# The chunks of the count matrix spread over three slots fewer of the relation stage

### Which function is being tuned?

```python
def _L1_gnn_ref(x, norm, weight, w_comp, h_bias, loop_weight, src, dst, etypes):
    a = w_comp[etypes]
    z = x[src]
    msg = a[:, 0:1] * (z @ weight[0])
    for b in range(1, num_bases):                 # 8 bases
        msg = msg + a[:, b:b + 1] * (z @ weight[b])
    msg = msg * norm
    agg = jax.ops.segment_sum(msg, dst, num_segments=num_nodes)
    return jax.nn.relu(agg + h_bias + x @ loop_weight)

x = _layernorm(x + _L0_gnn_ref(...))
x = _layernorm(x + _L1_gnn_ref(x, ..., src, dst, edge_type_64))
x = _layernorm(x + _L2_gnn_ref(x, edge_index, ...))   # its second half uses the counts
x = _layernorm(x + _L3_gnn_ref(x, edge_index, ...))   # uses the counts, as planes
```

### What does the change do?

The last argument of the spread is changed: the chunks go to slots 8 to 180 where they went to slots 8 to 183. Nine slots take two chunks where six did; the rest take one. The slots for preparing the edge tables follow from `slot_of` and move with it. SyncE's loop issues a block's stores in the first group behind the block's last chunk, so the order of issues moves as well.

```diff
     NC = NB * NCHUNK
-    slot_of = [SLOT0 + c * (NSL - SLOT0 - 2) // NC for c in range(NC)]
+    slot_of = [SLOT0 + c * (NSL - SLOT0 - 5) // NC for c in range(NC)]
     prep_slot = [max(0, slot_of[2 * NCHUNK * j] - 7) for j in range(NJ)]
     turn_slot = [max(2, slot_of[2 * NCHUNK * j] - 4) for j in range(NJ)]
```

### What does the profiler show before the change?

One profiled execution on the slowest core, in us unless ns is written; L12 is line 12 of the kernel. 1 busy time (PEld: TensorE's weight loads), 2 busy tenths in 40 slices (PEclk: granted clock), 3 DMA queues, 4 the chain that ended last, 5 costly groups with the idle time before them and its releaser, 6 DMA issues. The chain is left out here.

```text
span 4302.8 us, 62945 instructions
## 1 busy us (share of the span) xinstructions
PE 2855.5 (66%) x19910; PEld 2542.4 (59%) x19911; DVE 2983.0 (69%) x7075; ACT 1294.5 (30%) x1568; POOL 2650.9 (62%) x2665
## 2 busy tenths in 40 slices
PE   3676667666746656666657466666666657997688
PEld 2566656665635555555556355565555547887566
DVE  4767776777666666666565577777777777996545
ACT  2323232323234444444441223222222313443100
POOL 3777777777537777777771477777777733554000
PEclk7566656665666676777679677777877768998799
DMA  2222222222234555545551233333333314541453
GB/s 73 61 62 62 60 61 60 60 58 58 49 77 118 140 143 138 137 129 140 144 145 55 79 105 105 104 105 104 104 104 105 104 54 98 116 114 46 117 181 88
DMA packets 163300, 415.61 MB, mean 97 GB/s; under 512 B 61299, under 2 KB 88271, under 8 KB 156840
## 3 DMA queue, kind: packets, MB, share of 16 engines
q0 software_dynamic: 95296, 224.30, 18.8%
q1 hardware_dynamic: 64404, 187.52, 16.5%
q10 hardware_dynamic: 3432, 1.61, 0.1%
HBM read 345.77 MB, written 67.48 MB: 96 GB/s over the span
## 5 line engine op out<-in xcount | busy, mean ns | idle before, releaser
L558 POOL DMA_INDIRECT e21G<-table,e21src x858 | 824.3, 961 | 391.0 <-issue 254.3
L558 POOL DMA_INDIRECT e0G<-table,e0src x858 | 821.4, 957 | 325.4 <-issue 251.2
L1533 POOL DMA_INDIRECT t1G<-table,t1idx x806 | 762.3, 946 | 324.9 <-issue 241.3
L1608 PE MATMUL t1psW<-t1CO,t1G 128*128 128x192 f32 x1612 | 443.8, 440 | 206.1 <-issue 181.0
L1608 PEld LDWEIGHTS t1psW<-t1CO,t1G 128*128 128x128 f32 x1612 | 379.2, 264 | 212.7 <-issue 182.9
L591 PE MATMUL e0psQ<-Q,e0OT 121*128 x1716 | 306.8, 317 | 39.5 <-issue 35.0
L591 PEld LDWEIGHTS e0psQ<-Q,e0OT 121*128 121x128 f32 x1716 | 304.7, 281 | 45.0 <-issue 45.0
L598 PE MATMUL e21psQ<-Q,e21OT 121*128 x1716 | 242.7, 289 | 98.5 <-DVE e21G L843 59.0
L1859 DVE TENSOR_TENSOR t1AT<-t1AT,t1psW 128x192 f32 x186 | 65.1, 350 | 342.7 <-PE t1psW L1608 342.5
L2287 POOL TENSOR_TENSOR e22Z<-e22Z,e22C 121x847 f32<-121x847 f32 (+1 forms) x104 | 200.2, 1956 | 166.3 <-ACT e22Z L2278 166.3
L598 PEld LDWEIGHTS e21psQ<-Q,e21OT 121*128 121x128 f32 x1716 | 208.7, 194 | 133.2 <-DVE e21G L843 88.1
(11 more groups left out here) (453 smaller groups left out, 5925.5 us busy)
## 6 DMA issues: line engine op xcount, KB each, us to landing
e22C<-counts SPq DMA_DIRECT2D x26, 1487.0 KB
llC<-planes SPq DMA_DIRECT2D x52, 743.5 KB
Q<-in_type_p SPq DMA_DIRECT2D x62, 416.0 KB
counts<-X SPq DMA_DIRECT2D x13, 1487.0 KB
planes<-SKIP SPq DMA_DIRECT2D x26, 743.5 KB
counts<-RES SPq DMA_DIRECT2D x13, 1487.0 KB
e0G<-table,e0src POOLq DMA_INDIRECT x858
e21G<-table,e21src POOLq DMA_INDIRECT x858
```

The costliest lines, as they stand in the source:

```text
L558: nc.gpsimd.indirect_dma_start(out=G[:, u, t, 0:width], out_offset=None, in_=table, in_offset=bass.IndirectOffsetOnAxis(ap=src[:, u, t:t + ...
L1533: nc.gpsimd.indirect_dma_start(out=G[:, q % 2, t, :], out_offset=None, in_=table, in_offset=bass.IndirectOffsetOnAxis(ap=idx[:, q * GT + t ...
L1608: mmi = nc.tensor.matmul(psW[:, k % 2, 0:WIN * NBAS], G[:, q % 2, t, :], CO[:, k % 2, i].rearrange("p b w -> p (b w)"), start=(i == 0), st ...
```

### How long did it take before?

| what | value |
|---|---|
| time, median of 3 runs | 4309.91 us (4303.96 to 4313.04) |
| the profiled execution: its own time / its span | 4304.6 us / 4302.8 us |
| granted TensorE clock, mean over the span | 0.738 of full speed |
| PE busy | 2855.5 us (66%) |
| DVE (VectorE) busy | 2983.0 us (69%) |
| POOL (GpSimd) busy | 2650.9 us (62%) |
| ACT (ScalarE) busy | 1294.5 us (30%) |
| the gathers of this stage (L1533) | 806, 762.3 us busy, 946 ns each |
| last addition to AT (L1859) begins at | 2288.3 us of the span |

### What was predicted before the run?

GpSimd's gathers, one every 1.24 us, were taken to set the relation stage's pace; only the tail could gain: 6.9 us plus up to 1.4, -7 to -8 us carried to the end, giving 4302.4 us, between 4296 and 4310.

### Did it help?

About level: a run takes 0.23% less time than it did.

| what | before | after |
|---|---|---|
| time, median (runs) | 4309.26 us (7 runs, 4302.76 to 4313.04) | 4296.82 us (7 runs, 4294.42 to 4298.11) |
| ratio after / before, 95% interval | | 0.9977 (0.9967 to 0.9986) |
| the profiled execution's span | 4302.8 us | 4294.1 us |
| beginning of the last gather to beginning of the last addition to AT ("the tail" below) | 12.5 us | 8.3 us |

What follows compares the result with a forecast made beforehand.

Steps and rivals of the forecast that it cites:

- the sum: Tail of the relation stage: 6.9 us gained, up to 1.4 us more at the faster pace; together -7 to -8 us.
- The cause: Tail of the relation stage: TensorE's 8.5 us wait for the last four gathers is gathers queued behind the stores.
- Three slots are 16.1 us: Relation stage: three slots are 13 gathers, 16.1 us, so the last counts store goes out near 2256.7, not 2272.80.
- Out of the way near 2269, with time to catch up: Relation stage's end: store holds gathers up 12.5 us, until near 2269; last slots catch up, last matmuls start near 2278.4.
- The faster pace: Last eight matmuls of the tail: 1.54 us as in the slot before, not 2.90 us; up to 1.4 us more gain.
- Carried undiminished to the end: From the tail to the kernel's end: the whole -7 to -8 us stays, 0.17% or so.
- The rival, a lower clock in the closing stretch: Behind the tail: TensorE without rest could get clock 0.70, not 0.95; costs some 15 us, 4317 us; slower had chance 0.06.
- GpSimd's pace: Relation stage: 161 gathers in 200 us, one every 1.24 us, unchanged by closer chunks; last gather still issued by 2276.8.

### Why the time came out in the forecast range, and which terms were off

The prediction was 4302.4 us, 4296 to 4310, and the measured 4296.82 us lies at the lower edge of that range. The change was forecast at -7 to -8 us, "just inside 0.2%"; the medians came out 12.4 us apart (ratio 0.9977) and, in a second set of runs, 9.4 us (0.998). The kernel got faster because the last block's stores no longer hold up the last gathers of the relation stage. That cause was named rightly. Two terms of the sum, the lead of the store and how long it is in the way, and the last step, that the gain reaches the end unchanged, were not right. That the time still lies in the range is in part luck: the tail gave less than the sum had, and the attention, a later stage, took less time by chance or for a reason that stays open.

**The cause, which held.** The prediction read TensorE's wait of 8.5 us for the last four gathers as gathers queued behind the last block's stores (counts, then planes, 2.2 MB together, issued by SyncE). That is the main cause of the measured outcome. In the kernel before, no compute engine worked during most of the wait, while the DMA engines moved some 198 GB/s, and 15 GB/s once TensorE had started again (the columns are those of busy time by stretch: us and instructions of PE, PEld, DVE, ACT and POOL, granted clock, DMA share, GB/s):

```profile
2276.00:2280.00 4.00, 0.00 (x0) 0.00 (x0) 0.00 (x0) 0.00 (x0) 0.83 (x1) 0.99 0.72 199
2280.00:2284.00 4.00, 0.00 (x0) 0.00 (x0) 0.00 (x0) 0.00 (x0) 0.00 (x0) 0.50 0.65 198
...
2286.00:2290.00 4.00, 3.65 (x14) 3.16 (x14) 0.58 (x2) 0.52 (x2) 0.00 (x0) 0.50 0.04 15
```

Two runs show it from two sides. With the spread of before and only the last stores held back until all gathers were in, the wait fell to 1.8 us, the time from the beginning of the last gather to the beginning of the last addition (the tail) from 12.5 to 5.3 us, and the kernel took 0.9979 of the time (0.9969 to 0.9988). With the first 25 blocks moved as in the change and only the last block left in its old slots, the tail was 12.8 us and the ratio 1.0006 (0.9997 to 1.0015). The Trainium skill, in "DMA: Bandwidth & Descriptors", section "Issuing engines are not separate DMA queues", says that transfers started by SyncE and by GpSimd end up on the same 16 DMA engines and interleave there; the 8.5 us against 1.8 us fit that, though no run shows at which point of their way the gathers wait.

**Three slots are 16.1 us: mis-sized.** The prediction took the last store to go out three slots, 16.1 us, sooner. The last counts store went out at 2261.39 in place of 2272.80, 11.4 us sooner (12.5 us in a second trace). The slots fall into groups of three, and the new slot of the last chunk, 180, is the first of its group: TensorE makes the coefficients of the next group ahead of the last chunk, and waited 2.55 us for ScalarE to match the types and then worked 1.1 us on them before it counted. Old slot 183, the first of the last group, has no next group behind it, and TensorE counted 0.3 us behind the slot's matmuls. That is 3.3 of the missing 4.7 us; the rest was not followed. So a slot is not a fixed time for the work that rides on it.

**Out of the way near 2269, with time to catch up: missed.** The prediction let the store hold the gathers up for 12.5 us, as before, and the last slots catch up behind it. TensorE restarted at 2276.18, 14.8 us behind the store's issue (14.9 us in the second trace), and had three slots to work off in one run of 26 matmuls, 7.08 us, when the last gather had already left GpSimd. An estimate for the longer time: from the store's issue to TensorE's restart the DMA engines moved 193 GB/s over 12.51 us before and 199 GB/s over 14.79 us after, 0.53 MB more, and GpSimd issued 4 gathers in the first stretch and 12 in the second, eight more of 64 KB (128 rows of 128 f32), which is 0.52 MB. By this estimate the 12.5 us were not the stores' alone but theirs and the gathers' beside them; no run varied the gathers alone. The faster pace that was to give up to 1.4 us more came only in part: the 26 matmuls began at a granted clock of 0.50 (2276 to 2280). So the tail went to 8.3 us (6.2 us in the second trace), from 12.5 and 13.2 us in two traces of before: 4 to 7 us, and not 7 to 8. With the chunks three slots further ahead the waiting was over at 2260.14, and the tail was 5.8 us: of the leads tried, only that of six slots gave the time to catch up that the prediction had reckoned with.

**"Carried undiminished to the end": held up to the attention, missed there.** The last addition began 4.9 us sooner than before (6.5 us in the second trace), and the dense attention, 1,300 us behind the change, 4.9 us sooner (7.4 us). From the beginning of the attention's last product to the end of the span each of the seven traces below took 351.6 to 352.8 us. What differs besides is the attention itself, from its first activation to the beginning of its last product. A fall in the last column is a wait of TensorE for VectorE, 1.4 to 1.8 us long, behind which the granted clock was under 0.7 over the next 4 us (the longer waits, one at the attention's beginning and two at its end, are followed by a low clock in every trace and not counted):

| trace | attention begins at | takes | granted clock in it | falls |
|---|---|---|---|---|
| before | 3612.7 | 337.3 us | 0.96 | 2 |
| before, second trace | 3612.2 | 343.4 us | 0.94 | 5 |
| last block left in its old slots | 3613.1 | 337.4 us | 0.96 | 2 |
| changed | 3607.8 | 333.8 us | 0.97 | 0 |
| changed, second trace | 3605.3 | 337.4 us | 0.96 | 2 |
| three slots fewer still | 3604.3 | 343.4 us | 0.94 | 5 |
| last stores held back | 3605.1 | 339.9 us | 0.95 | 3 |

The three kernels' traces with the late store or the late last block reach the attention at 3612.2 to 3613.1, the four with the store out of the gathers' way at 3604.3 to 3607.8; most of that is the gain of the tail. The attention then takes 333.8 us and 1.8 to 2.0 us more for each fall, in executions of one and the same program as between kernels. Waits just as long had no fall behind them, so their length alone does not decide. With the attention left out of both kernels the medians lay 5.1 us apart (five runs each, 3918 to 3925 and 3912 to 3918 us), about the tail; with it 9.4 and 12.4 us. So some 4 to 7 us of the measured gain seem to appear only with the attention there, which five runs and a median of before that came out between 4304.66 and 4312.04 us from set to set do not settle. The kernel before's 74 times lie in a lower part, 4299 to 4307 us, and an upper one, 4309 to 4315 us, about half in each, while 15 of the changed kernel's 17 lie between 4294 and 4299 us and two at 4302 and 4304 us. If the upper part is the slower attention, as the two traces of before have it (4304.6 us with 337.3, 4310.07 us with 343.4), the changed kernel met it less often; why is open. That its arrival time decides it was not tried by itself; the spread over three slots fewer still, which reached the attention 3.5 us sooner than the changed kernel's first trace, was not spared (343.4 us in its trace, and a ratio of only 0.9989).

**The rival, a lower clock in the closing stretch, did not come.** Its condition was that TensorE loses its rest ahead of the closing products. It kept an idle time of 11.3 us, only ahead of the third last slot and not of the last, and the 110 us behind the tail were granted 0.95 before and after, with 83.4 and 82.9 us of TensorE's work. With the last stores held back the rest shrank to 3.7 us, and the 110 us behind the tail were still granted 0.95, with 83.1 us of work:

```profile
2282.00:2392.00 110.00, 83.08 (x566) 64.94 (x564) 67.51 (x235) 12.05 (x63) 0.00 (x0) 0.95 0.17 49
```

So the closing stretch kept its clock with a third of that rest.

**GpSimd's pace, which held.** 161 gathers in 200 us before and after, and the last gather begins at 2275.88 and 2275.12; from the first of the stage's gathers to the last it took 1040.1 to 1041.5 us in all nine traces, whatever the spread. Packing the chunks closer cost nothing.

### What carries over to other kernels?

A store of megabytes that is issued while the last small transfers of a stage are under way can set the end of that stage, as it did here; look for the idle time of the consumer right behind the store's issue, and issue the store so far ahead that what piles up can be caught up as well, or behind the last of them if something can hide it. A static spread over slots moves work by what shares its slot, not by slots times the mean: count what the engine must do first in the new place. A delay read beside a store may belong to all that moves meanwhile, and need not be the same where more is issued. And where the gain is a few microseconds, take two traces of the unchanged kernel before a difference in a distant stage is read as the change's.

### What did the runs show of the hardware?

- A gather of GpSimd was used by TensorE 1.8 us behind the end of its issue with no store in flight, and 8.5 us behind it with 2.2 MB of stores issued by SyncE during the last four gathers (2272.80 and 2275.64, the gathers from 2272.14 to 2276.83); the DMA engines moved 198 to 199 GB/s from 2276 to 2284, in that wait.
- The same program's dense attention took 337.3 us in one execution and 343.4 us in another, with a granted clock of 0.93 in two 50 us stretches of the slower one where TensorE was busy for 45.4 and 45.3 us. That lies between the two levels, 1.2 and 2.4 GHz, so part of each stretch ran at the lower one although TensorE was busy for 91% of it.
- Between the longer waits at its beginning and end, falls of the clock in the attention came behind waits of TensorE for VectorE of 1.4 to 1.8 us: none in the trace of 333.8 us, two in those of 337.3 and 337.4, three in that of 339.9, five in those of 343.4. A wait of 1.78 us was followed by a granted clock of 0.67 over 4 us in one trace and of 1.00 in another. What decides between them is not shown.
